# FFN scales spread over the partitions by TensorE instead of by DMA, with new buffers and a new order of the last stretch

**Trace summary.** How to read it: one execution, slowest core, us unless ns; L and a number is a source line. 1 busy time by engine, 2 the same in 40 slices (tenths; PEclk the granted TensorE clock), 3 DMA queues, 4 the chain that set the end, 5 groups by cost and what they waited for, 6 DMA issues and landing times.

```text
span 520.0 us, 8544 instructions; the slowest of 8 cores (507.2 to 520.0 us)
## 1 busy us (share of the span) xinstructions
PE 435.0 (84%) x2880; PEld 243.2 (47%) x2880; DVE 400.1 (77%) x614; ACT 379.3 (73%) x607; POOL 377.0 (72%) x244
## 2 busy tenths in 40 slices
PE   0688897999999989999999999999998873052685
PEld 0534444455555545554555555455555432051563
DVE  3576686899998999999897879788888664465762
ACT  5373895989997997899899889898978851234330
POOL 5392582898899699969979986997787893433330
PEclk9988998999999999999999999999999986566998
DMA  8633382358336443934564452554242305998800
GB/s 200 195 103 89 115 229 75 122 151 270 115 130 223 143 163 99 294 98 161 157 175 129 137 181 86 177 185 164 87 160 83 109 14 154 286 301 297 264 3 21
DMA packets 25591, 79.90 MB, mean 154 GB/s; under 512 B 5246, under 2 KB 6056, under 8 KB 25548
## 3 DMA queue, kind: packets, MB, share of 16 engines
q1 hardware_dynamic: 25548, 79.35, 49.2%
HBM read 78.79 MB, written 0.54 MB: 153 GB/s over the span
## 4 chain that ended last, share of the span: by engine, by line
PE 46%; DVE 14%; ACT 10%; DMA 10%; POOL 10%; issue 8%; SPq 1%; POOLq 0%; ACTq 0%; DVEq 0%
PE bank L388 14%; PE bank L389 13%; PE bank L390 13%; POOL wr L1421 5%; DMA sst<-sgu 3%; PE bank L493 3%; DVE wst L1196 3%; DMA wst<-w_in 3%; DVE hid L1044 3%; DMA sst<-sdn 2%; POOL mh L1428 1%; ACT wr L740 1%; ACT hid L765 1%; DVE hid L1233 1%; ACT yhl L857 1%
## 5 line engine op out<-in xcount | busy, mean ns | idle before, releaser
L1421 POOL TENSOR_TENSOR wr<-wst,wr 128x1024 bf16<-128x1024 f32 x104 | 224.3, 2173 | 33.7 <-ACT wr L740 33.7
L1044 DVE SCALAR_TENSOR_TENSOR hid<-bank,cparam,hid 128x511 f32<-128x511 f32 (+2 forms) x192 | 143.0, 746 | 29.8 <-ACT hid L765 25.1
L388 PE MATMUL bank<-hT,wr 128*128 128x512 bf16 (+1 forms) x320 | 117.1, 370 | 6.4 <-DVE hid L1044 3.8
L389 PE MATMUL bank<-hT,wr 128*128 128x512 bf16 (+1 forms) x320 | 116.9, 369 | 0.0
L390 PE MATMUL bank<-hT,wr 128*128 128x512 bf16 (+1 forms) x320 | 116.6, 368 | 0.0
L740 ACT ACTIVATE wr<-wst 128x1024 bf16<-128x1024 f32 x104 | 108.8, 1055 | 6.4 <-DMA wst<-w_in 6.4
L1437 POOL TENSOR_TENSOR x<-x2f,x 128x512 bf16<-128x512 f32 x48 | 55.5, 1158 | 40.5 <-ACT x L838 40.5
L765 ACT ACTIVATE hid<-bank,cparam 128x512 f32<-128x512 f32 x64 | 49.7, 776 | 24.0 <-PE bank L390 23.4
L388 PEld LDWEIGHTS bank<-hT,wr 128*128 128x128 bf16 x320 | 31.7, 99 | 40.4 <-DVE hid L1044 6.5
L390 PEld LDWEIGHTS bank<-hT,wr 128*128 128x128 bf16 x320 | 31.7, 99 | 35.2 <-issue 2.2
L389 PEld LDWEIGHTS bank<-hT,wr 128*128 128x128 bf16 x320 | 31.7, 99 | 31.4 <-issue 1.8
(11 more groups left out here) (256 smaller groups left out, 945.0 us busy)
## 6 DMA issues: line engine op xcount, KB each, us to landing
wst<-w_in SPq DMA_DIRECT2D x72, 512.0 KB, 4.1
wst<-w_out SPq DMA_DIRECT2D x32, 512.0 KB, 3.3
sst<-sgu SPq DMA_DIRECT2D x14, 512.0 KB, 8.5
wst<-wgu SPq DMA_DIRECT2D x10, 512.0 KB, 8.5
wst<-wdn SPq DMA_DIRECT2D x7, 512.0 KB, 7.3
sst<-sdn SPq DMA_DIRECT2D x7, 512.0 KB, 6.5
fst<-wgu SPq DMA_DIRECT2D x4, 512.0 KB, 6.8
hid<-x SPq DMA_DIRECT2D x4, 256.0 KB, 4.3
```

The source lines that it names most:

```text
L388: pe.matmul(out_ap, a_hi, b_hi, start=first, stop=False)
L389: pe.matmul(out_ap, a_hi, b_lo, start=False, stop=False)
L1044: dve.scalar_tensor_tensor(out=o, in0=src, scalar=cparam[:, g, i, 3 - d:4 - d], in1=o, op0=ALU.mult, op1=ALU.add).then_inc(S["dve_tap"] if ...
L1421: pool.tensor_tensor(wr[:, 1, n % RS, :], wst[:, RAW_AT["unit", n] % RW, :], wr[:, 0, n % RS, :], ALU.subtract).then_inc(S["pool_Wl"], 1)
```

**Timings so far.**

| | us |
|---|---|
| device time, median of 3 | 519.12 (518.1 to 585.18) |
| the profiled execution | 521.72 |
| its span, slowest core | 520.0 (cores 507.2 to 520.0) |
| TensorE busy | 435.0 (84%) |
| VectorE busy | 400.1 (77%) |
| ScalarE busy | 379.3 (73%) |
| GpSimd busy | 377.0 (72%) |
| DMA | 79.9 MB, mean 154 GB/s |

**Computes.**

```python
x = layernorm(x + ssm_layer(x))          # in-projection, conv, 8 groups of 16 heads, gate, out-projection
w = (imatrix.astype(f32) - repeat(zeros, 128, axis=0)) * repeat(scales, 128, axis=0)   # gate, up, down
gate = silu(x @ gate_w)                  # 512 -> 1792
up = x @ up_w                            # 512 -> 1792
x = layernorm(x + (gate * up) @ down_w)  # 1792 -> 512
```

**Patch.** Scales of units 4 to 20 are no longer broadcast by DMA. They are loaded once, compactly, split by VectorE into three bf16 parts, stored to DRAM and read back as 63 rows (21 units times 3 parts). For each half of a unit TensorE multiplies a 63x128 selector by these rows, which writes the scales of that unit, on all 128 partitions, to a PSUM bank; VectorE multiplies the raw weights by that bank, 512 columns at a time. The selector is made by GpSimd and widened by ScalarE in three steps. Raw weights of units 0 to 6 and 12 to 14 go into three buffers of their own (fst); units 7 to 11 and 15 to 20 stay in the ring. Units 4 to 6 are loaded in periods 4 to 6. The low parts of units 6, 8, ... 20 are VectorE's, eight in place of five. From the last in-projection (group 7) on, every engine's program is written out call by call: seven of the FFN products stand ahead of x1, TensorE computes the first four gate/up pairs before the first down product, and GpSimd clears hT ahead of the low parts of the last out-projection units.

```diff
@@ -62,27 +62,28 @@
 NU = len(UNITS)
 NFU = len(FFN_UNITS)
 RW = 5
-RSC = 3
+RF = 3
 RS = 8
 AHEAD = 4
 NE = 4
-MIXED = 8
+ON_RING = [7, 8, 9, 10, 11, 15, 16, 17, 18, 19]
 
 
 def raw_order():
 
-    return [("unit", n) for n in range(NU)] + [("ffn", f) for f in range(NE, NFU)]
+    return [("unit", n) for n in range(NU)] + [("ffn", f) for f in ON_RING]
 
 
 RAW = raw_order()
 RAW_AT = {x: r for r, x in enumerate(RAW)}
-FFN_FIRST = 1
-FFN_LATE = [6, 4, 2, 2, 2, 1]
-FFN_MAIN = NFU - sum(FFN_LATE)
-LO_ON_DVE = [f < NE or f in (8, 11, 14, 17, 20) for f in range(NFU)]
+LO_ON_DVE = [f < NE or f in (6, 8, 10, 12, 14, 16, 18, 20) for f in range(NFU)]
+BESIDE = [f for f in range(NFU) if f not in ON_RING]
+WITH_SUMS = list(range(11, NFU))
...
+NS = 3 * NFU
+SG, SD = 2 * ND * U // P, ND * U // P
...
+    scale_dram = nc.dram_tensor("scale_parts", [3, NFU * U], BF16, kind="Internal").ap()
...
-    sst = sb("sst", [P, RSC, U])
-    fst = sb("fst", [P, U])
+    fst = sb("fst", [P, RF, U])
...
-        return fst[:, :] if f < NE else wst[:, RAW_AT["ffn", f] % RW, :]
+        return fst[:, f % RF, :] if f in BESIDE else wst[:, RAW_AT["ffn", f] % RW, :]
+
+    def unit_row(f):
+
+        kind, a, b = FFN_UNITS[f]
+        return 2 * a + b if kind == "gu" else 2 * ND + a
+
+    def raw_loaded(f):
+
+        if f in BESIDE:
+            return ld_f[f % RF], 16 * sum(i % RF == f % RF and i <= f for i in BESIDE)
+        r = RAW_AT["ffn", f]
+        return ld_w[r % RW], 16 * (r // RW + 1)
+
+    def early_scale(f):
+
+        return fw[:, f, :, :].rearrange("p a c -> p (a c)").bitcast(F32)
+
+    def scale_bank(f, half):
+
+        return (bB if half else bL[1]) if f in WITH_SUMS else bP[half]
...
-                if f >= NE:
+                if f in BESIDE:
+                    for former in [i for i in BESIDE if i < f and i % RF == f % RF][-1:]:
+                        sem, value = lo_done(former)
+                        sp.wait_ge(S["act_Fh"], former + 1)
+                        sp.wait_ge(S[sem], value)
+                else:
                     raw_free(RAW_AT["ffn", f])
-                elif f > 0:
-                    sem, value = lo_done(f - 1)
-                    sp.wait_ge(S["act_Fh"], f)
-                    sp.wait_ge(S[sem], value)
                 kind, a, b = FFN_UNITS[f]
                 src, sc, row = (wgu, sgu, 2 * a + b) if kind == "gu" else (wdn, sdn, a)
-                sem = ld_f if f < NE else ld_w[RAW_AT["ffn", f] % RW]
-                sp.dma_start(raw_unit(f).bitcast(I32), src[row, :, :]).then_inc(sem, 16)
-                if f >= RSC:
-                    sp.wait_ge(S["dve_dq"], f - RSC + 1)
-                sp.dma_start(sst[:, f % RSC, :], sc[row:row + 1, :].broadcast_to([P, U])).then_inc(ld_sc[f % RSC], 16)
+                sp.dma_start(raw_unit(f).bitcast(I32), src[row, :, :]).then_inc(raw_loaded(f)[0], 16)
+                if f < NE:
+                    sp.dma_start(early_scale(f), sc[row:row + 1, :].broadcast_to([P, U])).then_inc(ld_sc[f % 2], 16)
+
+            def spread_scales():
+
+                sp.dma_start(ssc[:, 0:SG], sgu.rearrange("r u -> (r u)").rearrange("(p c) -> p c", c=SG)).then_inc(S["ld_ss"], 16)
+                sp.dma_start(ssc[:, SG:], sdn.rearrange("r u -> (r u)").rearrange("(p c) -> p c", c=SD)).then_inc(S["ld_ss"], 16)
+
+            def store_scales():
+                sp.wait_ge(S["dve_ss"], 1)
+                for part in range(3):
+                    sp.dma_start(scale_dram[part, 0:P * SG].rearrange("(p c) -> p c", c=SG), ssp[:, part, 0:SG]).then_inc(S["st_ss"], 16)
+                    sp.dma_start(scale_dram[part, P * SG:].rearrange("(p c) -> p c", c=SD), ssp[:, part, SG:]).then_inc(S["st_ss"], 16)
+
+            def load_scales():
+                sp.wait_ge(S["st_ss"], 16 * 6)
+                for part in range(3):
+                    sp.dma_start(scales[part * NFU:(part + 1) * NFU, :], scale_dram[part, :].rearrange("(r u) -> r u", u=U)).then_inc(S["ld_sp"], 16)
...
+                if s == 6:
+                    load_scales()
                 if s == 5:
+                    store_scales()
...
-            for kind, n in RAW[NU - MIXED:]:
-                if kind == "unit":
-                    load_unit(n)
-                else:
-                    load_ffn(n)
-                if kind == "ffn" and n == NE:
-                    load_zero_terms()
+            load_ffn(7)
+            load_zero_terms()
+            load_ffn(8)
+            load_ffn(9)
+            load_ffn(10)
+            load_ffn(11)
+            load_ffn(12)
+            load_ffn(14)
+            load_ffn(13)
+            load_ffn(15)
+            load_ffn(17)
+            load_ffn(19)
+            load_ffn(16)
+            load_ffn(18)
+            load_ffn(20)
...
+            def scale_rows(f):
+
+                for half in range(2):
+                    n = 2 * (f - NE) + half
+                    if f == NE:
+                        pe.wait_ge(S["ld_sp"], 16 * 3)
+                        pe.wait_ge(S["act_pick"], 3)
+                        pe.wait_ge(S["dve_conv"], NC * G)
+                        pe.wait_ge(S["act_gate"], 2 * G)
+                    elif f == WITH_SUMS[0]:
+                        pe.wait_ge(S["dve_yg"], 2 * G)
+                        pe.wait_ge(S["dve_acc"], G)
+                    else:
+                        pe.wait_ge(S["dve_dqh"], n - 1)
+                    pe.matmul(scale_bank(f, half)[:, :], pick_unit[:, unit_row(f), :], scales[:, half * HALF:(half + 1) * HALF],
+                              start=True, stop=True).then_inc(S["pe_sc"], 1)
...
+            y_diag(g6, 1)
+            scores(g7)
+            scale_rows(4)
+            y_channels(g6, 0)
+            y_from_state(g6, 1)
+            decay_logs(g7, 0)
+            hid_tokens(g7, 4)
+            hid_tokens(g7, 5)
+            decay_logs(g7, 1)
+            scale_rows(5)
+            decay_logs(g7, 2)
+            hid_tokens(g7, 6)
+            decay_logs(g7, 3)
+            y_channels(g6, 1)
+            project_out(g6, 0)
+            scale_rows(6)
+            states(g7, 0)
+            scale_rows(7)
+            hid_tokens(g7, 3)
+            hid_tokens(g7, 7)
+            project_out(g6, 1)
+            project_out(g6, 2)
+            project_out(g6, 3)
+            y_from_state(g7, 0)
+            y_diag(g7, 0)
+            y_diag(g7, 1)
+            scale_rows(8)
+            states(g7, 1)
+            y_channels(g7, 0)
+            scale_rows(9)
+            y_from_state(g7, 1)
+            project_out(g7, 0)
+            y_channels(g7, 1)
+            project_out(g7, 1)
+            scale_rows(10)
+            project_out(g7, 2)
+            project_out(g7, 3)
+            scale_rows(11)
+            x1_transposed()
+            scale_rows(12)
+            x1_sums()
             gate_up(0)
+            scale_rows(13)
             gate_up(1)
-            for d in range(ND):
-                down(d)
-                if d + 2 < ND:
-                    gate_up(d + 2)
+            gate_up(2)
+            scale_rows(14)
+            gate_up(3)
+            scale_rows(15)
+            down(0)
+            scale_rows(16)
+            down(1)
+            scale_rows(17)
+            gate_up(4)
+            scale_rows(18)
+            down(2)
+            scale_rows(19)
+            gate_up(5)
+            scale_rows(20)
+            gate_up(6)
+            down(3)
+            down(4)
+            down(5)
+            down(6)
...
+                us = slice(ND * i, ND * (i + 1))
+                act.activation(pick_unit[:, us, :], unit_of[:, us].unsqueeze(2).to_broadcast([NS, ND, P]), ACT.Copy).then_inc(S["act_pick"], 1)
...
+            hi("o", g7, 2)
+            ffn_hi(4)
+            ffn_hi(5)
+            hi("o", g7, 3)
+            ffn_hi(6)
+            state_hi(g7, 1)
+            y_hi(g7, 0)
+            ffn_hi(7)
+            ffn_hi(8)
+            y_hi(g7, 1)
+            square(g7)
+            x1_hi()
+            ffn_hi(9)
             group_sums_hi(0, bT_[1][0:NR, 0:P])
-            prepare(next(places))
...
+            ffn_hi(10)
+            ffn_hi(11)
             silu_hidden(0)
-            for d in range(ND):
...
-                if d + 1 < ND:
-                    silu_hidden(d + 1)
...
+            ffn_hi(12)
+            ffn_hi(13)
+            hidden_hi(0)
+            silu_hidden(1)
+            silu_hidden(2)
+            hidden_hi(1)
+            hidden_hi(2)
+            silu_hidden(3)
+            ffn_hi(14)
+            ffn_hi(15)
+            ffn_hi(16)
+            silu_hidden(4)
+            ffn_hi(17)
+            ffn_hi(18)
+            ffn_hi(19)
+            hidden_hi(3)
+            hidden_hi(4)
+            silu_hidden(5)
+            silu_hidden(6)
+            ffn_hi(20)
+            hidden_hi(5)
+            hidden_hi(6)
             group_sums_hi(1, bL[0][0:NR, 0:P])
...
+                dve.wait_ge(*raw_loaded(f))
+                raw = raw_unit(f)
```

(404 more changed lines are left out.)

239 lines of the change are left out of this document (99 added, 140 removed).

**Outcome.** Faster: a run takes 6.0% less time than it did.

The kernel after took 488.61 us (486.72 to 515.8), beside 519.68 us for the kernel before; the ratio is 0.9399, 95% interval 0.9353 to 0.9446, faster by about 31 us. The longest time, 515.8 us, is of an execution in which one die showed a lower granted clock (0.90 to 0.94); the comparisons leave such executions out.

What follows compares the result with a forecast made beforehand. The prediction took DMA to limit the stretch behind x1 before, and TensorE's work after: 519 us less 35 from the tail plus 5 at the end of attention gives 489, rounded to 490 us, 8 in 10 between 479 and 503.

Steps and rivals of the forecast that it cites:

- DMA limits the stretch behind x1, and without 8.7 MB of broadcasts it stops being the limit: Last 85 us: DMA 91% busy at 280 GB/s; removing 8.7 MB of broadcasts saves about 31 us of transfers.
- The tail of 51 us on the slowest core: Behind x1: 40.4 us matmuls, about 5 scale matmuls, about 6 first waits and final normalization; 51 us in place of 86.
- The count of VectorE's work: Behind x1: some 13 products, seven low parts and hidden work take VectorE about 32 us, below TensorE's time.
- Seven preparations ahead of x1: End of attention: seven products, their high parts and two GpSimd low parts on busy engines, charged as 5 us.
- VectorE, reading scales from PSUM, paces the tail: Not-faster case: attention ends 15 us later, VectorE makes the tail 70 us, total 518; chances 0.04 same, 0.02 slower.

**Why the time was right and its cause was not.**

The prediction said 490 us and the kernel took 488.6. It rested on four steps.

**"DMA limits the stretch behind x1, and without 8.7 MB of broadcasts it stops being the limit": the failed step.** The DMA engines were 91% busy there, and the chain of waits ran through scale rows landing. Yet the kernel before with its broadcasts cut to a sixteenth (the scales on the other partitions left out) took 513.0 us: about 9 of the 31 us. And the kernel after, with 5.2 MB of such broadcasts added in that stretch, took 490.7 us with the DMA engines of its slowest core over 90% busy for 26 us. In the old kernel VectorE's line of preparations was nearly as long as the transfers. The trace showed that too and I did not add it up: VectorE was busy 46 of 86 us behind x1, its products took 1.65 us on average where the shortest took 1.21, and each stood in line with high and low parts and hidden values. With the transfers taken away this line still kept the tail at 76.7 us, where it had been 82.4.

**The tail of 51 us on the slowest core: right, 49.3 us measured.** It was added up as 40 us for TensorE's 450 matmuls, 5 us for some 20 scale matmuls and 6 us for the first waits and the last steps. In the new kernel TensorE is busy 41.7 us of the tail, of which 6.0 us are 18 scale matmuls and about 35.7 us the other matmuls; 7.6 us remain. The granted clock from 450 to 480 us is full, 1.00, in place of 0.64 in the old kernel from 434 to 490 us. The count of VectorE's work was off as well: 13 products behind x1 and 32 us, where the change leaves ten products and VectorE was busy 35 us, still less than TensorE. A bound by TensorE's work does not depend on what had held TensorE up before, and that is why the time came out right from a wrong cause. That the total came within 2 us is in part luck: on average over the cores the tail shrank by 33.2 us, not 35, and x1 came 1.0 us later, not 5, two errors that in part cancel (between the two slowest cores it was 37 us less and 3.9 us later).

**Seven preparations ahead of x1 were entered as a cost of 5 us: they cost 1.0 us on average and are the main cause of the gain.** With these seven units prepared behind x1 instead, the new kernel took 508.2 us, 17 to 20 us more: the tail grew from 49.2 to 68.3 us while x1 stayed where it was (433.0 against 432.8 us). They fill VectorE's idle time at the end of attention (32.2 of 34 us busy, 20.9 before), and they spare TensorE most of its waits for products behind x1 (10.5 us without them, 1.6 with them). Part of the 19 us is the way in which the scale matmuls had to be threaded between the matmuls of the first pairs; how much was not separated.

**"VectorE, reading scales from PSUM, paces the tail" was the named danger: the sign was wrong.** PSUM is what makes the early preparation cheap. With the same program and the second input taken from SBUF (the scales left out), the kernel took 508.5 us, and x1 came 16.4 us later, near the 15 us of delay that the danger allowed for, but by reading from SBUF and not from PSUM; half products grew from 0.68 to as much as 6.3 us while GpSimd worked, and the seven units ahead of x1 took VectorE 21.3 us in place of 9.0. From PSUM all 34 stay between 0.673 and 0.689 us. The Trainium skill, "SBUF — State Buffer", section "Who interferes with whom", says that a VectorE instruction with two SBUF inputs contends with a GpSimd instruction that reads SBUF, and that one with at most one SBUF input, outside the modes that use both ports, does not; the traces agree, with 1.65 us for the mean product from SBUF in the old kernel and 0.68 us, without spread, for each half from PSUM.

The main cause of the 31 us, then: seven of the seventeen late FFN units are prepared in idle VectorE time ahead of x1, and the scales are spread through PSUM so that VectorE does not stand behind GpSimd there. Neither half is enough: early preparation with SBUF operands makes x1 16 us later, and PSUM operands without early preparation leave a tail of 68 us. The two losses do not add up to the gain; each run leaves the other parts in.

Step by step, the tail of 82.4 us falls to 76.7 when the old kernel loses its broadcasts, to 68.3 in the new kernel with the seven units still behind x1, and to 49.2 in the new kernel. The middle 8.4 us belong to the PSUM operands, the buffers, the sharing out of low parts and the new order together; which of them earns it was not tested. Removing the traffic is worth about 9 us in the old order; in the new one, putting 5.2 of the 8.7 MB back cost 0 to 2 us. In the old kernel, issuing the zero terms later, which let the transfers start earlier, was worth about 4 us by itself, and nothing that could be told apart once the broadcasts were cut (512.3 against 513.0 us); the earlier clearing of hT was not undone in the new kernel. Putting TensorE's group sums first, with the rest of the old order and without the broadcasts, was worth nothing (514.1 against 513.0 us).

**What to carry to other kernels.**

When a transfer and the work that follows it are both long, take the busy time of every engine behind the same point, in line with its waits, before calling one the limit; the DMA share of 91% here showed that DMA was full, and not how much sooner the kernel would end with less traffic. Then look for idle time of the next engine ahead of the point where the work is needed, and ask what its operands share with the neighbour that is busy there. A bound by the last engine left may give the right time and says nothing of the cause: here the early preparations, entered as a cost, were worth 17 to 20 of 31 us. Undo one part at a time before crediting any.

**What the runs showed of the hardware.**

In the new kernel with the products' second input moved from PSUM to SBUF, one VectorE operation, 0.68 us alone, took 6.26 us on each of the eight cores, beside a row of three GpSimd operations (1.16 us, then two of together 4.20 us). It began while GpSimd's clearing of hT, ahead of that row, still ran, did not get in between two operations of the row, and ended some 0.5 us after the last. Whether the clearing held it too was not separated; the half product before it, beside the clearing alone, took about 1.5 us. Small operations are hit as well: in the new kernel as it stands, the low part of the hidden values, both of whose inputs are in SBUF, takes 0.41 us alone and 2.35 us where GpSimd's low part runs.

```profile
461.10 3.21 POOL L1910 TENSOR_TENSOR hid<-wst,hid 128x1024 bf16<-128x1024 f32 x1 [9.87 <-ACT hid L1092]
```
```profile
462.24 2.35 DVE L1637 TENSOR_TENSOR hf<-fsg,hf 128x256 bf16<-128x256 f32 x1
```
